# The last MLP chunk of a transformer layer: the order of its down products, a second buffer for kept values, and the final store in four parts

### Which function is being tuned?

```python
def _L0_ffn_ref(x, w_gate, w_up, w_down):
    h = silu(einsum('bsh,hi->bsi', x, w_gate)) * einsum('bsh,hi->bsi', x, w_up)
    h_sparse = _sparsify_2to4(h)      # of every 4 neighbours keep the 2 of largest magnitude
    return einsum('bsi,ih->bsh', h_sparse, w_down)
...
x = x + ga * attention(layernorm(x) * (1 + ca) + sa)     # x: 1 x 4096 x 512
h = layernorm(x) * (1 + cb) + sb
x = x + gb * _L0_ffn_ref(h, w_gate, w_up, w_down)        # inner size 2048
```

### Which lines change?

In the last chunk alone: the down product of the third quarter is issued after the fourth quarter's last gate and up products (before: ahead of them), directly in front of the fourth quarter's own down product. The kept values of the fourth quarter go to `hT[0]`, a buffer of the same shape that the last chunk doesn't use otherwise, and ScalarE no longer waits for the third quarter's down product before it writes them. The store of the last chunk is cut into four, one for each block of 128 rows, each issued when its block has been added.

```diff
+        def kept_in(c, i):
+            return hT[NCH % 2] if last(c) and i == IC - 1 else kept
...
             chunks(sp, chunk)
-            sp.wait_ge(out_ready, NCH * BPC)
-            sp.dma_start(out_v[NCH - 1], x_mid[(NCH - 1) % 2][:, :, :]).then_inc(out_stored[(NCH - 1) % 2], 16)
-            for par in range(2):
-                sp.wait_ge(out_stored[par], NCH // 2 * 16)
+            par = (NCH - 1) % 2
+            for b in range(BPC):
+                sp.wait_ge(out_ready, (NCH - 1) * BPC + b + 1)
+                sp.dma_start(out_v[NCH - 1][:, b, :], x_mid[par][:, b, :]).then_inc(out_stored[par], 16)
+            sp.wait_ge(out_stored[1 - par], NCH // 2 * 16)
+            sp.wait_ge(out_stored[par], (NCH // 2 - 1 + BPC) * 16)
...
-                            mm = pe.matmul(y_ps[b][:, :], kept[:, kp, a, b * P:(b + 1) * P],
+                            mm = pe.matmul(y_ps[b][:, :], kept_in(c, i)[:, kp, a, b * P:(b + 1) * P],
...
-                    if i > 0:
+                    if i > 0 and not (last(c) and i == IC - 1):
                         down(c, i - 1)
-                    elif not (isinstance(c, int) and c == 0):
+                    elif i == 0 and not (isinstance(c, int) and c == 0):
                         down(c - 1, IC - 1)
...
             chunks(pe, chunk)
+            down(NCH - 1, IC - 2)
             down(NCH - 1, IC - 1)
...
-                    if a == 0:
+                    if a == 0 and not (last(c) and i == IC - 1):
                         if i > 0:
                             wait(act, down_done, c * (IC - 1) + i)
                         else:
                             wait(act, y_ready, c * BPC)
-                    act.activation(kept[:, 0, a, :], hid[i % 2][:, a, :], ACT.Copy).then_inc(kept_high, 1)
+                    act.activation(kept_in(c, i)[:, 0, a, :], hid[i % 2][:, a, :], ACT.Copy).then_inc(kept_high, 1)
...
-                    op = dve.tensor_tensor(kept[:, 1, 2 * b:2 * b + 2, :], here[:, 2 * b:2 * b + 2, :],
-                                           kept[:, 0, 2 * b:2 * b + 2, :], ALU.subtract)
+                    op = dve.tensor_tensor(kept_in(c, i)[:, 1, 2 * b:2 * b + 2, :], here[:, 2 * b:2 * b + 2, :],
+                                           kept_in(c, i)[:, 0, 2 * b:2 * b + 2, :], ALU.subtract)
```

### Where does the old version spend its time?

One profiled execution on the slowest core, in us unless ns is written; L12 is line 12 of the kernel. 1 busy time (PEld: TensorE's weight loads), 2 busy tenths in 40 slices (PEclk: granted clock), 3 DMA queues, 4 the chain that ended last, 5 costly groups with the idle time before them and its releaser, 6 DMA issues. The chain is left out here.

```text
span 2890.3 us, 59068 instructions
## 1 busy us (share of the span) xinstructions
PE 2778.4 (96%) x24336; PEld 1339.8 (46%) x24336; DVE 2073.7 (72%) x2198; ACT 1704.0 (59%) x2212; POOL 383.5 (13%) x267
## 2 busy tenths in 40 slices
PE   6999969999999999999999988999999999999997
PEld 3888823333333343333433333455545555555553
DVE  3777759999899989999889876754555555555543
ACT  3677668888988889888889864322222222222221
POOL 2888820000000000000000001000000000000000
PEclk8999979999999999999999999999999999999999
DMA  4344456668565675567555453110101010101000
GB/s 158 98 113 107 112 116 162 147 154 177 130 148 130 141 169 151 126 145 168 137 125 126 107 128 117 63 44 1 44 1 44 0 44 1 44 1 44 1 15 15
DMA packets 194753, 271.23 MB, mean 94 GB/s; under 512 B 93776, under 2 KB 142928, under 8 KB 179152
## 3 DMA queue, kind: packets, MB, share of 16 engines
q0 software_dynamic: 18432, 123.74, 19.0%
q1 hardware_dynamic: 176080, 143.99, 18.1%
HBM read 111.97 MB, written 42.20 MB: 53 GB/s over the span
## 5 line engine op out<-in xcount | busy, mean ns | idle before, releaser
L1028 ACT ACTIVATE squares<-pair_ps 128x1024 f32<-128x1024 f32 (+3 forms) x1152 | 1047.1, 961 | 119.5 <-PE pair_ps L905 114.6
L1213 DVE TENSOR_TENSOR powers<-squares 128x2048 f32<-128x2048 f32 x404 | 906.5, 2284 | 106.6 <-ACT squares L1028 105.1
L925 PE MATMUL pair_ps<-powers,shared 128*32 128x512 f32 (+3 forms) x4608 | 556.8, 558 | 14.6 <-ACT squares L1028 14.6
L943 PE MATMUL pair_ps<-powers,ones 128*32 128x512 f32 (+3 forms) x3744 | 444.5, 549 | 0.0
L1548 ACT ACTIVATE shared<-ring,unscale 128x512 f32<-128x512 f32 x128 | 87.9, 687 | 527.2 <-PE ring L1455 527.2
L905 PE MATMUL pair_ps<-q_stack,shared 128*32 128x512 f16 (+3 forms) x5120 | 359.0, 364 | 5.1 <-ACT squares L1028 2.4
L1469 PE MATMUL y_ps<-w_down,kept 128*128 128x512 f16 x1536 | 340.4, 382 | 10.6 <-DVE kept L1665 10.6
L1625 DVE SCALAR_TENSOR_TENSOR hid<-ring,unscale,shared 128x512 f32<-128x512 f32 x128 | 96.0, 750 | 299.4 <-ACT shared L1548 299.4
L905 PEld LDWEIGHTS pair_ps<-q_stack,shared 128*32 128x32 f16 x5120 | 138.9, 97 | 338.4 <-issue 270.3
L905 PE MATMUL pair_ps<-first_q,shared 128*32 128x512 f16 (+3 forms) x4096 | 283.6, 362 | 8.9 <-DVE ones L1095 7.6
L1469 PEld LDWEIGHTS y_ps<-w_down,kept 128*128 128x128 f16 x1536 | 151.2, 98 | 195.3 <-DVE kept L1665 11.0
(11 more groups left out here) (176 smaller groups left out, 3375.3 us busy)
## 6 DMA issues: line engine op xcount, KB each, us to landing
power_sum<-powers POOLq DMA_DIRECT2D x108, 1024.0 KB, 7.9
shared<-qk_scr SPq DMA_DIRECT2D x128, 128.0 KB, 4.7
x_in<-in_x SPq DMA_DIRECT2D x32, 256.0 KB, 2.9
v_scr<-v_out SPq DMA_DIRECT2D x32, 256.0 KB, 2.6
qk_scr<-qk_round SPq DMA_DIRECT2D x32, 256.0 KB, 2.4
qk_scr<-qk_rest SPq DMA_DIRECT2D x32, 256.0 KB, 2.4
first_q<-qk_scr SPq DMA_DIRECT2D x64, 128.0 KB, 3.7
shared<-v_scr SPq DMA_DIRECT2D x32, 256.0 KB, 5.8
```

Of the source, the lines that this page charges most:

```text
L925: mm = pe.matmul(sums_ps(j)[hh * D:(hh + 1) * D, 0, n0:], v_grp[:, i, hh * D:(hh + 1) * D], both(powers, st, POWBUF)[:, hh, n0:], start=(i ...
L943: mm = pe.matmul(sums_ps(j)[hh * D:(hh + 1) * D, 1, n0:], ones[:, :], both(powers, st, POWBUF)[:, hh, n0:], start=(i == 0), stop=(st == ch ...
L1028: act.activation(half(squares, u, SQBUF)[:, :, n0:], score_ps(u)[:, :, n0:], ACT.Square).then_inc(squares_ready, 1)
L1213: dve.tensor_tensor(pw[:, :, :], sq[:, :, :], sq[:, :, :], ALU.mult).then_inc(dve_powers, 1)
```

### What were the times without the change?

| what | before |
|---|---|
| time, median of 3 runs | 2891.77 us |
| the profiled execution's own time | 2892.03 us |
| its span | 2890.3 us |
| TensorE (PE) busy | 2778.4 us, 96% of the span |
| VectorE (DVE) busy | 2073.7 us, 72% |
| ScalarE (ACT) busy | 1704.0 us, 59% |
| granted TensorE clock, mean | 0.983 of full speed |

### What was expected?

TensorE was taken to bound the last chunk, except in one hole of 10.55 us. An earlier end of the last down product (12.6 us) and a shorter store (about 2 us) sum to 14.6 us: 2877.2 us, between 2875.4 and 2879.6.

### Faster or slower?

New time over old: 0.9941, so faster.

| what | before | after |
|---|---|---|
| time, median of 6 runs | 2892.34 us | 2877.60 us (2872.86 to 2881.62) |
| ratio after to before | | 0.9941, interval 0.9923 to 0.9958 |
| the profiled execution's own time | 2892.03 us | 2877.42 us |
| its span | 2890.3 us | 2875.7 us |

The kernel is faster: 14.6 us between the two profiles, and 17.1 us by the ratio (0.0059 of 2892), with an interval of 12 to 22 us. The medians of the same runs differ by 14.7 us. The ratio comes out as that of the means does (2877.17 to 2894.34 us), and two of the six runs of the kernel before (2897.54 and 2901.60 us) lie far above its other four (2891.04 to 2892.91 us); without these two the means differ by 14.6 us. The two profiles are compared first, since in them one can see where the time went.

What follows compares the result with a forecast made beforehand.

Steps and rivals of the forecast that it cites:

- The hole is filled, all but some 0.2 us: Before the last down product: the third quarter's 10.36 us down product covers the 10.55 us ScalarE and VectorE chain.
- The buffer of its own is what allows the overlap: Fourth quarter's kept values: without a separate buffer they would wait for the third quarter's down product.
- TensorE doesn't cool down, so the last product takes 10.36 us instead of 12.62: Last down product: no half-clock start (0.51 for 4.3 us), ending near 2872.1 rather than 2884.73 us.
- The last store is shorter by about 2 us: Tail after the last add: 256 KB left to store lands in 2.4 us, where 1 MB takes 5.1.
- The way to a slower end: Last chunk: comparisons still wait for the third quarter's product, four queued stores end 4 us later: about 2896 us; slower 0.01.

### Why the prediction's sum was right and its range too narrow

The main cause of the gain is that the third quarter's down product, 10.36 us of TensorE work, now runs while VectorE selects the last quarter's values. Before, TensorE stood still there for 10.56 us; now it waits 0.20. That is 10.36 us of the 14.7 us by which the last stretch became shorter. The clock that stays up gives 2.07 us more, and the smaller last store 2.2 to 2.3. In the same stretch, the end of the program from one mark on, the kernel before takes 44.25 us and the changed one 29.55. The two down products and the hole stand in the timeline of the kernel before (in brackets: idle time of the engine before, and what ended it):

```profile
2845.85 10.52 PE L1469 MATMUL y_ps<-w_down,kept 128*128 128x512 f16 x48
...
2872.11 12.61 PE L1469 MATMUL y_ps<-w_down,kept 128*128 128x512 f16 x48 [10.56 <-DVE kept L1665]
```

The prediction's steps:

- **The hole is filled, all but some 0.2 us.** Right. It argued that the selection's chain keeps its 10.55 us and that a product of 10.36 us covers it. The chain measured 10.55 us again, and the wait left over 0.20. The chain didn't grow although ScalarE and VectorE now work beside a busy TensorE.
- **The buffer of its own is what allows the overlap.** Right. With the new order but the common buffer, the last stretch was 5.1 us longer than with the whole change: a hole of 3.69 us came back, and with it a slower last product (12.22 us).
- **TensorE doesn't cool down, so the last product takes 10.36 us instead of 12.62.** Right in kind, a little too large: it took 10.55 us, so the term is 2.07 and not 2.26 us. The 10.36 us was read from the chain, where a product right behind another one is counted only from the end of that other (2846.01 us), though its own first matmul had started at 2845.85; the timeline gives that product 10.52 us. A product that starts after a wait, like the last one, shows its whole length. That the clock is the cause, and not the fresh values or the wait for VectorE, was shown with the kernel before and 48 matmuls in the hole whose result nobody reads: the clock was granted at 1.00 (2.4 GHz) instead of 0.51 (about the 1.2 GHz level), the last product took 10.53 us, and the stretch was 2.05 us shorter. The Trainium skill's page "TensorE: Matmul & The Clock Gate" (Part 1: The HAM clock gate) says that "the default state is throttled, and activity releases the throttle". The traces agree: 0.51 after 10.56 us of standing still, and 1.00 after the filled hole.
- **The last store is shorter by about 2 us.** Right in kind, a little too small. The store of 256 KB landed in 2.0 us and the one of 1 MB in 4.3; the tail behind the last add is 2.5 us where it was 4.8. With the single store put back the tail was 4.7 us and the last stretch 2.2 us longer. The prediction quoted the median landing times of whole groups of stores, nearly all of them earlier in the kernel (2.4 and 5.1 us); they differ by 2.7 us, which it took down to about 2 without a working. The Trainium skill's page "DMA: Bandwidth & Descriptors" (Anatomy of one DMA) splits a transfer on GpSimd's path into about 2.0 us that don't depend on size and a part that grows with the bytes. By its figures a store of 256 KB would take an estimated 2.6 us and one of 1 MB 4.4. These stores go by SyncE's queue and landed in 2.0 and 4.3 us, so on this queue both took less than that, the small one 0.6 us less and the large one 0.1.
- **The way to a slower end**, with the comparisons waiting and four stores queued one behind another, didn't come about: the wait on the product was gone (0.20 us), the adds hand over a bank every 2.59 us, and a store lands within 2.0. The prediction had set 4.3 us for each of these stores, which is what the 1 MB store took; no run shows it for 256 KB.

The sum was 14.6 us. The errors of its terms (0.2 too much for the last product, 0.2 to 0.3 too little for the store) cancel, and the two profiles differ by 14.6 us. The forecast of 2877.2 us stands against a median of 2877.6. That it is so close is in part luck: besides the terms that cancel, the two profiled executions happened to reach the last stretch within 0.10 us of each other (2846.05 and 2846.15 us), while a second trace of the changed kernel reached it at 2843.78.

The step that failed is the range, 2875.4 to 2879.6 us, and behind it a term that the prediction put at nothing without giving a reason: how far executions differ ahead of the last stretch. It started from 2891.77 us, the median of three runs that lay within 1.7 us of each other, and gave no working for the width. Six runs of the changed kernel went from 2872.86 to 2881.62 us, and 25 of the kernel before from 2887.02 to 2902.14. The ratio of the runs, 0.9941 (a gain of 17.1 us, interval 12 to 22), taken to those 2891.77 us, gives 2874.7 us, just under the range, though the gain in the trace is the forecast one. The excess comes from two high runs of the kernel before, 2897.54 and 2901.60 us; the medians of the same runs differ by 14.7 us. The same changed kernel, run again beside 25 runs of the kernel before, gave 0.9949, which is 14.7 us (interval 10 to 19) and would be 2877.0. In the traces the scatter isn't in the stretch that was changed: that stretch was 29.55 and 29.52 us long in the two traces of the changed kernel, while its start lay anywhere from 2843.78 to 2847.75 us in six traces of the two kernels and their variants. Most of that 4 us had arisen when the MLP began (1745.9 to 1749.9 us). Its cause stays open, and so does where the rest of the scatter of runs, which was not traced, comes from.

### What carries over to other kernels?

A software pipeline that hides one stage under the next has nothing left to hide the last one. Hold back independent work of about the same length for that hole, and give the last stage a buffer of its own, since the common one orders it behind the very work that was held back. Count the hole, the clock after it and the last store as separate terms; and draw the range from how far whole runs scatter, not from three of them, while the gain itself is read from a stretch inside one trace.

### What did the runs show that was not expected?

With the new order but the common buffer, a hole of 3.69 us was left in front of the last down product. It cost that product almost as much as the hole of 10.56 us in the kernel before: 1.69 and 2.07 us, in one trace each. In the long hole the granted clock was already down when TensorE started again (0.71 on average over the hole, 0.51 at the start of the product). In the short one it was 1.00 during the hole and fell only after the start (0.65 on average from 2865.92 to 2869.30 us). The weight loads of the last product show it (start, length, and in brackets the idle time before): the first six take 0.98 us together, the next eight start about 0.43 us apart, and the last 34 take 7.22 us, 0.21 us each.

```profile
2865.91 0.98 PEld L1475 LDWEIGHTS y_ps<-w_down,kept 128*128 128x128 f16 x6 [4.19 <-DVE kept L1672]
...
2867.09 0.15 PEld L1475 LDWEIGHTS y_ps<-w_down,kept 128*128 128x128 f16 x1 [0.20 <-issue]
2867.52 0.15 PEld L1475 LDWEIGHTS y_ps<-w_down,kept 128*128 128x128 f16 x1 [0.28 <-issue]
```

So the first matmuls behind a hole can be fast and the next ones slow, and a clock of 1.00 inside a hole doesn't say that it did no harm.
